# A graph layer on one core: loads moved to ScalarE's queue, eight columns gathered by the sync engine, scatters one group later

## The chip, the core and the metric

The kernel runs on one core of a Trainium2 chip. The core has five instruction streams that run side by side and meet at semaphores: TensorE (PE, matmuls), VectorE (DVE), ScalarE (ACT), GpSimd (POOL) and the sync engine (SP), which only issues transfers. Transfers are carried by 16 DMA engines that all streams share. The metric is the device time of one execution in microseconds (us), median over runs.

## What is computed

One message-passing layer over 100,000 nodes with 128 features each and 25,000 edges sorted by destination, followed by a residual and a layer norm:

```python
src, dst = edge_indices[:, 0], edge_indices[:, 1]
edge_input = concatenate([x[src], x[dst]], axis=-1)
h = relu(edge_input @ msg_w1 + msg_b1)
message = h @ msg_w2 + msg_b2
messages = segment_sum(message, dst, num_segments=100000)
u = relu(concatenate([x, messages], axis=-1) @ upd_w1 + upd_b1)
out = layernorm(x + u @ upd_w2 + upd_b2)
```

## The kernel before

**Tiling.** The nodes are cut into 49 groups of 2048 rows (`NODES`, 16 rows of x in each of 128 partitions, 1 MB) and the edges into 49 groups of 512 (`EDGES`, four columns of 128 edges). Step t of the main loop, t = 0 to 49, works on node group t and on edge group t-1. Every engine has its own hand-written sequence of instructions for a step; the order is fixed in the code, and there is no scheduler.

**Nodes.** A node group is loaded into `node_x` (a ring of `RING` = 4), turned on PE, split by ACT and DVE into a high and a low part, multiplied by the weights (`node_pre`), passed through a relu on ACT (`node_relu`, four times a step), multiplied by `w_out` (`rows_out`), and added to x on DVE (`residual`), which writes `node_z`. ACT and DVE normalise it one to two steps later. ACT marks its part with `act_normed`, DVE with `dve_normed`, and SP then stores the group (`store`, semaphore `z_stored`).

**Edges.** Each edge group needs the rows x[src] and x[dst], four columns of 128 rows each, in `src_x` and `dst_x` (rings of `AHEAD` = 8). POOL fetches a column with one indirect DMA (`gather_rows`, L870). The messages of one destination are summed by a scan on DVE (L713), which reads flags `same` that say whether an edge has the destination of the one before it. The updated destination rows in `edge_z` overwrite rows of the output: POOL scatters them with four indirect DMAs a group (`scatter`, L896). A scatter of group g may only run once node group g+1 is stored, so it waits for `z_stored` of that store, and for `dve_normed`.

**POOL's order.** For g = 0 to 48: gather the four src columns of g, the four dst columns of g, then scatter group g-`LATE`, with `LATE` = 6. The last `LATE` groups are scattered after the loop.

**SP's order.** In iteration t SP loads node group t+3 (`load_x`, L262, waits for a slot of the ring), loads the flags of group t+2 (`load_same`, L268), gathers some rows one by one, and stores node group t-2. The rows are the src column 3 of every sixth group (`BY_ROW`: 8, 14, 20, 26, 32, 38), which POOL then leaves out: `gather_by_row` reads 20 or 24 row numbers into registers (L285, one TENSOR_LOAD) and issues one 512-byte DMA for each (L289), a sixth of the column an iteration (`BY_ROW_STEPS`). The short last column of group 48 is fetched in the same way, in src and in dst, in iterations 42 to 45.

**ACT's order around the change.** Near the end of step t: four normalising blocks (L568), `message_bias` (L579), `node_relu` of quarter 3 (L550), two more normalising blocks, and then the first copy of step t+1 (L542) and `edge_relu` (L556).

Of the kernel before, what the change touches and what calls it, by code (L numbers as in the profile page):

```python
# [21 lines left out]
AHEAD = 8  # L22
LATE = 6
EPS = 1e-5
# [4 lines left out]

BY_ROW_STEPS = (24, 20, 24, 20, 20, 20)  # L30
BY_ROW_LAST = 42

# [7 lines left out]
def gnn_resnorm(nc, x, src, dst, msg_w1, msg_b1, msg_w2, msg_b2, upd_w1, upd_b1, upd_w2, upd_b2, out):  # L40
# [17 lines left out]
    assert 0 < REST_ROWS <= 2 * BY_ROW_STEPS[1] and sum(BY_ROW_STEPS) == P  # L58
    BY_ROW = [g for g in range(AHEAD, GROUPS - 2 * len(BY_ROW_STEPS) + 2, len(BY_ROW_STEPS))]
    assert BY_ROW[-1] <= BY_ROW_LAST and BY_ROW_LAST + 4 < GROUPS - 1  # L60
# [35 lines left out]
    with ExitStack() as ctx:  # L96
# [69 lines left out]
        def early(tile, q, n, dt):  # L166
# [24 lines left out]
            sem(n) for n in ("lists_f", "lists_turned", "tables_made", "flags_made"))  # L191
        x_in, z_stored, same_in = sems("x_in", RING), sems("z_stored", RING), sems("same_in", RING)
        all_in, falls_made, falls_max, falls_added, unsorted_made = (
# [62 lines left out]
        def _(sp):  # L256
# [6 lines left out]

            def load_same(g):
                q = g % RING
                wait(sp, sum_done, g - RING + 1)
                row = goes_on[EDGES * g:EDGES * (g + 1)].rearrange("(a w) -> a w", a=1).partition_broadcast(P)
                sp.dma_start(same[:, q, :], row).then_inc(same_in[q], 16)  # L268

            def store(t):  # L270
                q = t % RING
                sp.wait_ge(act_normed, t + 1)
                sp.wait_ge(dve_normed, t + 1)
                if t == 0:
# [8 lines left out]

            def rows_by_row(to, c, what, first, n, done):
                _, index = nc.values_load_multi_w_load_instructions(  # L285
                    list_rows[c % P:c % P + 1, c // P, what, first:first + n], engines=[mybir.EngineType.SP],
                    min_val=0, max_val=N - 1, skip_runtime_bounds_check_because="it is the number of a row of x")
                for p in range(n):
                    sp.dma_start(to[first + p:first + p + 1, :], x[bass.ds(index[p], 1), :]).then_inc(done, 16)  # L289

            def gather_by_row(t):
                for k, g in enumerate(BY_ROW):
                    part = t - (g - len(BY_ROW_STEPS))
                    if 0 <= part < len(BY_ROW_STEPS):
                        if part == 0:

                            sp.wait_ge(turned, turn_place[g - AHEAD + 1, "src"] + 1)
                        rows_by_row(src_x[:, g % AHEAD, QUAD - 1, :], QUAD * g + QUAD - 1, SRC,
                                    sum(BY_ROW_STEPS[:part]), BY_ROW_STEPS[part], src_by_row[k % 2])
                part, g = t - BY_ROW_LAST, GROUPS - 1  # L300
                if 0 <= part < 4:
                    if part == 0:
                        sp.wait_ge(turned, turn_place[g - AHEAD + 1, "src"] + 1)
                    if part == 2:
                        sp.wait_ge(z_done, out_place[g - AHEAD + 1, "edge"] + 1)
                    to, what = (src_x, SRC) if part < 2 else (dst_x, DST)
                    half = REST_ROWS // 2
                    rows_by_row(to[:, g % AHEAD, QUAD - 1, :], COLS - 1, what, part % 2 * half,
                                REST_ROWS - half if part % 2 else half, rest_by_row)

# [41 lines left out]
            with nc.allow_non_contiguous_dma(reason="one destination a group"):  # L352
                sp.dma_start(last_dst[:, :], dst_pad[1:E_PAD + 1].rearrange("(a g w) -> a g w", a=1, w=EDGES)[:, :, EDGES - 1]).then_inc(last_dst_in, 16)
            sp.wait_ge(goes_on_out, 16)
            load_same(0)
            load_same(1)
            load_x(2)
            sp.wait_ge(lists_in, 16 * 6)
            for t in range(STEPS + 2):
                if has_nodes(t + 3):  # L360
                    load_x(t + 3)
                if 2 <= t + 2 < GROUPS:
                    load_same(t + 2)
                gather_by_row(t)
                if has_nodes(t - 2):
                    store(t - 2)
# [162 lines left out]
        def _(act):  # L529
            def copy_turned(t, what):  # L530
# [11 lines left out]
                act.activation(to, turned_ps[:, place % 2, :], ACT.Copy).then_inc(turn_copied, 1)  # L542

            def node_relu(t, k):
                act.wait_ge(pre_done, NQ * t + k + 1)

                before = (t, k - 2) if k >= 2 else (t - 1, k + 2)
                if before in out_place:
                    act.wait_ge(out_done, out_place[before] + 1)
                act.activation(node_u[:, k % 2, :], pre_ps[:, k % 2, :], ACT.Relu, bias=b_u[:, :]).then_inc(u_done, 1)  # L550
# [41 lines left out]
            def step(t):  # L592
# [32 lines left out]
                if edges:  # L625
                    message_bias(t)
                if nodes:
                    node_relu(t, 3)
# [18 lines left out]
        def _(dve):  # L647
# [60 lines left out]
            def sum_edges(t):  # L708
                g = t - 1
                dve.wait_ge(m_done, t)  # L710
                dve.wait_ge(same_in[g % RING], 16 * (g // RING + 1))
                wait(dve, sum_done, g)
# [322 lines left out]
```

## Time and profile before

| | |
|---|---|
| median of 3 runs | 748.49 us (747.43 to 748.52) |
| the profiled execution, its own time | 746.71 us |
| its span in the profile | 745.1 us |
| PE busy | 696.6 us (93%) |
| DVE busy | 686.3 us (92%) |
| ACT busy | 652.9 us (88%) |
| POOL busy | 560.3 us (75%) |
| granted TensorE clock | full from the second of 40 slices to the 38th |
| DMA | 148.41 MB, mean 199 GB/s |

The profile comes from one execution. Its span of 745.1 us is what the hardware recorded on the core, its own time of 746.71 us also holds what lies around the span. Busy shares are means over the whole span. POOL's count leaves out the gap of 0.30 us that stands ahead of each of its indirect DMAs, so it is to be read with the idle time of its rows.

### The profile page before, as it was taken

How to read it: one execution, taken by the hardware profiler on the slowest of the kernel's cores; microseconds unless marked ns; L12 is line 12 of the kernel's file. 1: busy time of each engine (PE TensorE's matmuls, PEld its weight loads, DVE VectorE, ACT ScalarE, POOL GpSimd, SP SyncE). 2: the span in 40 equal slices, each digit the busy share in tenths (PEclk: the TensorE clock that was granted, in tenths of full speed). 3: DMA queues.
4: the chain of work that ended last, by engine and by line, in shares of the span. 5: the costliest groups of instructions: out<-in, count | busy, mean ns of one | idle time of the engine just before them, and what ended most of it. 6: DMA issues, size and time to landing. Idle time of an engine off the chain costs nothing. (4 is left out here: it accounts for less than half of the span.)

```text
span 745.1 us, 17282 instructions
## 1 busy us (share of the span) xinstructions
PE 696.6 (93%) x4521; PEld 580.5 (78%) x4521; DVE 686.3 (92%) x1505; ACT 652.9 (88%) x1429; POOL 560.3 (75%) x591
## 2 busy tenths in 40 slices
PE   2999999999999999999999999999999999999930
PEld 1788888888888888888888888888888888888720
DVE  4799999999999999999999999999999999999940
ACT  1699999999999999999999999999999999999850
POOL 6777677777777777777777777777777777777776
PEclk9999999999999999999999999999999999999975
DMA  6847656656765665576566557546759655744341
GB/s 163 297 130 219 226 173 231 229 176 205 232 197 173 207 233 193 172 245 216 172 228 222 185 196 244 198 169 219 243 174 340 213 197 180 239 157 164 109 157 41
DMA packets 46259, 148.41 MB, mean 199 GB/s; under 512 B 15536, under 2 KB 24274, under 8 KB 33619
## 3 DMA queue, kind: packets, MB, share of 16 engines
q1 hardware_dynamic: 25489, 110.80, 42.1%
q0 software_dynamic: 18560, 36.49, 16.6%
q8 instruction: 37, 0.61, 0.4%
q14 instruction: 61, 0.50, 0.2%
q10 hardware_dynamic: 2112, 0.01, 0.2%
HBM read 84.71 MB, written 64.30 MB: 200 GB/s over the span
## 5 line engine op out<-in xcount | busy, mean ns | idle before, releaser
L568 ACT ACTIVATE node_z<-node_z,shift,scale 128x128 f32<-128x128 f32 x735 | 302.9, 487 | 0.0
L896 POOL DMA_INDIRECT out<-edge_z,out_t x196 | 192.8, 983 | 62.9 <-issue 60.7
L870 POOL DMA_INDIRECT dst_x<-in_x,dst_t x187 | 176.8, 946 | 57.0 <-issue 54.6
L870 POOL DMA_INDIRECT src_x<-in_x,src_t x181 | 174.0, 961 | 55.2 <-issue 51.2
L437 PEld LDWEIGHTS out_ps<-w_out,node_u 128*128 128x128 f32 x1568 | 206.8, 192 | 6.8 <-ACT node_u L550 0.7
L437 PE MATMUL out_ps<-w_out,node_u 128*128 128x128 f32 x1568 | 206.8, 275 | 0.1
L674 DVE BATCH_NORM_STATS2 stats<-node_z 128x6 f32<-128x256 f32 x392 | 149.7, 423 | 1.8
L653 DVE TENSOR_TENSOR node_xT<-turned_ps,node_xT 128x512 fp32r<-128x512 f32 x196 | 134.4, 685 | 9.4 <-ACT node_xT L542 3.1
L550 ACT ACTIVATE node_u<-pre_ps,b_u 128x512 f32<-128x512 f32 x196 | 133.7, 682 | 3.4 <-PE pre_ps L405 3.1
L669 DVE TENSOR_TENSOR node_z<-out_ps,node_x 128x512 f32<-128x512 f32 x196 | 133.1, 679 | 2.1 <-PE out_ps L437 1.9
L542 ACT ACTIVATE node_xT<-turned_ps 128x512 fp32r<-128x512 f32 x196 | 114.8, 586 | 8.4 <-PE turned_ps L397 8.4
L397 PE MATMUL turned_ps<-ident,node_x 128*128 128x128 f32 x784 | 118.1, 274 | 0.0
L402 PE MATMUL pre_ps<-node_xT,upd_parts 128*128 128x512 f32 x196 | 113.9, 581 | 0.0
L397 PEld LDWEIGHTS turned_ps<-ident,node_x 128*128 128x128 f32 x784 | 97.0, 141 | 16.6
L424 PE MATMUL out_ps<-b_parts,ones 128*128 128x512 bf16 x245 | 93.9, 383 | 0.0
L405 PE MATMUL pre_ps<-node_xT,upd_parts 128*128 128x512 f32 x196 | 82.6, 421 | 0.2 <-DVE node_xT L653 0.2
L403 PE MATMUL pre_ps<-node_xT,upd_parts 128*128 128x512 f32 x196 | 77.1, 393 | 0.0
L713 DVE TENSOR_TENSOR_SCAN summed<-same,summed,edge_ps 128x512 f32<-128x512 bf16 x48 | 60.7, 1264 | 2.1 <-ACT edge_ps L579 2.1
L556 ACT ACTIVATE edge_u<-edge_pre,b_u 128x512 f32<-128x512 f32 x49 | 35.5, 724 | 30.1 <-DVE edge_pre L721 28.9
L694 DVE TENSOR_SCALAR edge_z<-edge_z,scale,shift 128x128 f32<-128x128 f32 x196 | 60.1, 359 | 0.0
L437 PE MATMUL out_ps<-w_out,edge_u 128*128 128x128 f32 x392 | 52.4, 277 | 4.1 <-ACT edge_u L556 4.1
L405 PEld LDWEIGHTS pre_ps<-node_xT,upd_parts 128*128 128x128 f32 x196 | 36.8, 188 | 22.7 <-DVE node_xT L653 16.4
(95 smaller groups left out, 964.8 us busy)
## 6 DMA issues: line engine op xcount, KB each, us to landing
node_x<-in_x SPq DMA_DIRECT2D x49, 1024.0 KB
out<-node_z SPq DMA_DIRECT2D x48, 1024.0 KB, 5.1
src_x<-in_x SPq DMA_DIRECT2D x808, 0.5 KB
same<-goes_on SPq DMA_DIRECT2D x49, 128.0 KB
out<-edge_z,out_t POOLq DMA_INDIRECT x196
dst_x<-in_x,dst_t POOLq DMA_INDIRECT x187
src_x<-in_x,src_t POOLq DMA_INDIRECT x181
out<-node_z SPq DMA_DIRECT2D x1, 832.0 KB
```

The costliest lines, as they stand in the source:

```text
L397: c = pe.transpose(turned_ps[:, bank, j * P:(j + 1) * P], rows[:, q, first + j, :], ident[:, :])
L402: pe.matmul(to, weight[LOW], xT[:, HIGH, :], start=start, stop=False)
L405: return pe.matmul(to, weight[HIGH], xT[:, LOW, :], start=False, stop=stop)
L437: y = pe.matmul(out_ps[:, bank, j * P:(j + 1) * P], u[:, j * P:(j + 1) * P], w_out[:, :], start=False, stop=(j == QUAD - 1), skip_group_ch ...
L542: act.activation(to, turned_ps[:, place % 2, :], ACT.Copy).then_inc(turn_copied, 1)
L550: act.activation(node_u[:, k % 2, :], pre_ps[:, k % 2, :], ACT.Relu, bias=b_u[:, :]).then_inc(u_done, 1)
L568: scaled = act.activation(z, z, ACT.Identity, bias=shift[:, t % 2, b:b + 1], scale=scale[:, t % 2, b:b + 1])
L653: dve.tensor_tensor(to[:, LOW, :], turned_ps[:, place % 2, :], to[:, HIGH, :], ALU.subtract).then_inc(low_made, 1)
L669: dve.tensor_tensor(z, out_ps[:, place % 2, :].rearrange("p (j f) -> p j f", j=QUAD), rows, ALU.add).then_inc(z_done, 1)
L674: s = dve.bn_stats(stats[:, t % 2, b0 + j:b0 + j + 2, :].rearrange("p b s -> p (b s)"), z[:, j:j + 2, :].rearrange("p b f -> p f b"))
L870: pool.indirect_dma_start(to[:, j, :], None, x[:, :], bass.IndirectOffsetOnAxis(ap=index[:, c + j:c + j + 1], axis=0)).then_inc(done, 16)
L896: pool.indirect_dma_start(out[:, :], bass.IndirectOffsetOnAxis(ap=index[:, j:j + 1], axis=0), rows[:, j, :], None, bounds_check=N - 1, oob ...
```

## The change

1. **Loads.** `load_x` and `load_same` go from SP to ACT. ACT issues them in step t between `message_bias` and `node_relu` of quarter 3: node group t+3 in every step, and the flags of two groups with one transfer in every second step (`same_in` has two semaphores instead of four). In step 0 ACT also waits for the flags to be in memory. The loads of node groups 0, 1 and 2 stay on SP.
2. **Rows by SP.** `BY_ROW_STEPS` has five parts (28, 24, 28, 24, 24) instead of six, and `BY_ROW` is every fifth group: 8, 13, 18, 23, 28, 33, 38, 43. POOL leaves out eight columns instead of six (and, as before, one src and one dst column of group 48).
3. **SP's order.** An iteration now issues its rows, waits for `act_normed` and `dve_normed` (`normed`), reads the row numbers of the next iteration, and then stores.
4. **`LATE` = 7**: POOL scatters group g-7 after the gathers of g, and seven groups after the loop.

The core of the diff:

```diff
-LATE = 6
+LATE = 7
...
-BY_ROW_STEPS = (24, 20, 24, 20, 20, 20)
-BY_ROW_LAST = 42
+BY_ROW_STEPS = (28, 24, 28, 24, 24)
+BY_ROW_LAST = 43
...
-    BY_ROW = [g for g in range(AHEAD, GROUPS - 2 * len(BY_ROW_STEPS) + 2, len(BY_ROW_STEPS))]
+    BY_ROW = [g for g in range(len(BY_ROW_STEPS) + 3, BY_ROW_LAST + 1, len(BY_ROW_STEPS))]
...
-            sp.wait_ge(goes_on_out, 16)
-            load_same(0)
-            load_same(1)
             load_x(2)
             sp.wait_ge(lists_in, 16 * 6)
+            rows = numbers_of(0)
             for t in range(STEPS + 2):
-                if has_nodes(t + 3):
-                    load_x(t + 3)
-                if 2 <= t + 2 < GROUPS:
-                    load_same(t + 2)
-                gather_by_row(t)
+                gather_by_row(rows)
+                if has_nodes(t - 2):
+                    normed(t - 2)
+                rows = numbers_of(t + 1)
                 if has_nodes(t - 2):
                     store(t - 2)
...
+            def load_x(t):
+                q = t % RING
+                if t >= RING:
+                    act.wait_ge(z_done, out_place[t - RING, 3] + 1)
+                rows = x[first_node(t):first_node(t) + NODES, :].rearrange("(p j) f -> p j f", j=ROWS)
+                act.dma_start(node_x[:, q], rows).then_inc(x_in[q], 16)
+
+            def load_same(g):
+
+                q, n = g % RING, min(2, GROUPS - g)
+                wait(act, sum_done, g - RING + 2)
+                row = goes_on[EDGES * g:EDGES * (g + n)].rearrange("(a w) -> a w", a=1).partition_broadcast(P)
+                act.dma_start(same[:, q:q + n, :].rearrange("p g w -> p (g w)"), row).then_inc(same_in[q // 2], 16)
...
                 if edges:
                     message_bias(t)
+                if t == 0:
+                    act.wait_ge(goes_on_out, 16)
+                    load_same(0)
+                if has_nodes(t + 3):
+                    load_x(t + 3)
+                if (t + 1) % 2 == 0 and 2 <= t + 1 < GROUPS:
+                    load_same(t + 1)
                 if nodes:
                     node_relu(t, 3)
```

**On POOL, where the first scatter stands.** Before, it follows the gathers of group 6:

```order
L870 DMA dst_x<-in_x,dst_t 128x128 x4
L901 TENSOR_LOAD far [waits dve_normed,z_stored1,any_far_made,tables_made]
L917 COMPARE_AND_BRANCH
L896 DMA out<-edge_z,out_t 100000x128 x4
L917 UNCONDITIONAL_BRANCH
L921 DMA kept_rows<-edge_z 128x512
L922 DMA kept_index<-out_t 128x4
L919 UNCONDITIONAL_BRANCH
L870 DMA src_x<-in_x,src_t 128x128 x4
L870 DMA dst_x<-in_x,dst_t 128x128 x4
```

In the changed kernel, where the same code has other line numbers, it follows those of group 7:

```order
L894 DMA src_x<-in_x,src_t 128x128 x4
L894 DMA dst_x<-in_x,dst_t 128x128 x4
L925 TENSOR_LOAD far [waits dve_normed,z_stored1,any_far_made,tables_made]
L941 COMPARE_AND_BRANCH
L920 DMA out<-edge_z,out_t 100000x128 x4
L941 UNCONDITIONAL_BRANCH
L945 DMA kept_rows<-edge_z 128x512
L946 DMA kept_index<-out_t 128x4
L943 UNCONDITIONAL_BRANCH
L894 DMA src_x<-in_x,src_t 128x128 [waits turned]
```

The wait for the store of node group 1 (`z_stored1`) has moved behind eight more gathers; the branch around `kept_rows` and `kept_index` (not taken with these inputs) is the same.

**On ACT, the end of a step.** Before, between the normalising blocks and the relu stands `message_bias` alone:

```order
L568 ACTIVATE node_z<-node_z,shift,scale 128x128 [waits shift_done]
L568 ACTIVATE node_z<-node_z,shift,scale 128x128 x3
L579 ACTIVATE edge_ps<-edge_ps,b_fold 128x512 [waits m_pre]
L550 ACTIVATE node_u<-pre_ps,b_u 128x512 [waits out_done,pre_done]
L568 ACTIVATE node_z<-node_z,shift,scale 128x128 [waits shift_done]
```

In the changed kernel, in a step with an odd number:

```order
L585 ACTIVATE node_z<-node_z,shift,scale 128x128 [waits shift_done]
L585 ACTIVATE node_z<-node_z,shift,scale 128x128 x3
L596 ACTIVATE edge_ps<-edge_ps,b_fold 128x512 [waits m_pre]
L552 DMA node_x<-in_x 128x2048 [waits z_done]
L559 DMA same<-goes_on 128x1024
L567 ACTIVATE node_u<-pre_ps,b_u 128x512 [waits out_done,pre_done]
L585 ACTIVATE node_z<-node_z,shift,scale 128x128 [waits shift_done]
```

Two DMA issues have come in ahead of the relu; in a step with an even number it is the first of them alone.

**On SP, the boundary between two iterations.** Before:

```order
L289 DMA src_x<-in_x 1x128
L282 DMA out<-node_z 128x2048 [waits dve_normed,act_normed]
L262 DMA node_x<-in_x 128x2048 [waits z_done]
L268 DMA same<-goes_on 128x512 [waits sum_done]
L285 TENSOR_LOAD list_rows
L289 ISA
```

In the changed kernel:

```order
L288 DMA src_x<-in_x 1x128
L281 TENSOR_LOAD list_rows [waits dve_normed,act_normed]
L278 DMA out<-node_z 128x2048
L288 ISA
```

The two loads are gone, and the read of the row numbers stands between the wait for the normalised group and its store.

## Rows read from the trace of the kernel before

**Rows 1.** The page, costliest groups: name xcount | busy us, mean ns | idle us before, releaser.

```profile
L896 POOL DMA_INDIRECT out<-edge_z,out_t x196 | 192.8, 983 | 62.9 <-issue 60.7
L870 POOL DMA_INDIRECT dst_x<-in_x,dst_t x187 | 176.8, 946 | 57.0 <-issue 54.6
L870 POOL DMA_INDIRECT src_x<-in_x,src_t x181 | 174.0, 961 | 55.2 <-issue 51.2
```

**Rows 2.** Stretches: us, then PE, PEld, DVE, ACT, POOL busy (instructions), PEclk, DMA share, GB/s.

```profile
306.00:406.00 100.00, 100.00 (x651) 83.54 (x650) 98.05 (x215) 93.82 (x208) 76.18 (x79) 1.00 0.60 202
```

**Rows 3.** Timeline of POOL, first scatters: start, us, instruction [idle before <-releaser].

```profile
76.08 1.00 POOL L896 DMA_INDIRECT out<-edge_z,out_t  x1 [2.02 <-issue]
...
92.69 1.03 POOL L896 DMA_INDIRECT out<-edge_z,out_t  x1 [1.70 <-issue]
```

**Rows 4.** Line L282, the store issued at 70.0: who waited, and its landing.

```profile
L282 SPq DMA_DIRECT2D out<-node_z x1: 372/372/372, 70.0 to 70.0; - x1
...
  POOL out L896: 2.0, 1
...
DMA to landing us min/median/max: 4.7/4.7/4.7
```

**Rows 5.** Timeline of POOL, first scatter of group 47 and the last scatter.

```profile
732.88 0.97 POOL L896 DMA_INDIRECT out<-edge_z,out_t  x1 [0.30 <-issue]
...
741.80 0.97 POOL L896 DMA_INDIRECT out<-edge_z,out_t  x1 [0.30 <-issue]
```

**Rows 6.** The chain that ended last, the last store: start, us, what.

```profile
721.25 3.92 DMA out<-node_z
```

**Rows 7.** Timeline of DVE, the scans of steps 45 to 48.

```profile
659.81 1.26 DVE L713 TENSOR_TENSOR_SCAN summed<-same,summed,edge_ps 128x512 f32<-128x512 bf16 x1
...
674.51 1.26 DVE L713 TENSOR_TENSOR_SCAN summed<-same,summed,edge_ps 128x512 f32<-128x512 bf16 x1
...
688.58 1.27 DVE L713 TENSOR_TENSOR_SCAN summed<-same,summed,edge_ps 128x512 f32<-128x512 bf16 x1
...
703.40 1.26 DVE L713 TENSOR_TENSOR_SCAN summed<-same,summed,edge_ps 128x512 f32<-128x512 bf16 x1
```

**Rows 8.** Waits: who waited for whom: us in total, times, longest.

```profile
PE turned_ps L397 <- DMA dst_x<-in_x,dst_t: 1.6, 3, 0.7
```

**Rows 9.** Timeline of ACT in a steady step.

```profile
302.16 1.65 ACT L568 ACTIVATE node_z<-node_z,shift,scale 128x128 f32<-128x128 f32 x4
...
306.70 0.64 ACT L579 ACTIVATE edge_ps<-edge_ps,b_fold 128x512 f32<-128x512 f32 x1
307.27 0.68 ACT L550 ACTIVATE node_u<-pre_ps,b_u 128x512 f32<-128x512 f32 x1
...
309.81 0.72 ACT L556 ACTIVATE edge_u<-edge_pre,b_u 128x512 f32<-128x512 f32 x1 [0.61 <-DVE edge_pre L721]
```

**Rows 10.** Timeline of PE in the same step: the matmuls that read this relu.

```profile
308.34 1.05 PE L437 MATMUL out_ps<-w_out,node_u 128*128 128x128 f32 x8
```

**Rows 11.** Line L549 on ACT's sequencer: duration ns min/median/max, first and last start.

```profile
L549 ACTq EVENT_SEMAPHORE  x1: 17/17/17, 306.5 to 306.5; - x1
```

**Rows 12.** Timeline of SP's DMA issues in a steady iteration.

```profile
299.96 0.38 SPq L282 DMA_DIRECT2D out<-node_z  x1
300.40 0.42 SPq L262 DMA_DIRECT2D node_x<-in_x  x1
300.87 0.91 SPq L268 DMA_DIRECT2D same<-goes_on  x1
305.46 10.12 SPq L289 DMA_DIRECT2D src_x<-in_x  x24
315.68 0.38 SPq L282 DMA_DIRECT2D out<-node_z  x1
```

**Rows 13.** Line L285, the read of row numbers: duration ns min/median/max.

```profile
L285 SPq TENSOR_LOAD <-list_rows x40: 1389/3235/3865, 43.8 to 649.9; - x40
```

**Rows 14.** Line L268, the issue of the flags' load, from 60 to 700 us.

```profile
L268 SPq DMA_DIRECT2D same<-goes_on x43: 347/964/2966, 71.8 to 661.1; - x43
```

More of the change, by code:

```diff
@@ L191, in gnn_resnorm @@
             sem(n) for n in ("lists_f", "lists_turned", "tables_made", "flags_made"))
-        x_in, z_stored, same_in = sems("x_in", RING), sems("z_stored", RING), sems("same_in", RING)
+        x_in, z_stored, same_in = sems("x_in", RING), sems("z_stored", RING), sems("same_in", RING // 2)
         all_in, falls_made, falls_max, falls_added, unsorted_made = (
@@ L262, in load_x, with normed @@
                 sp.dma_start(node_x[:, q], rows).then_inc(x_in[q], 16)
[L264 to L268, printed above, removed]
+            def normed(t):
+                sp.wait_ge(act_normed, t + 1)
+                sp.wait_ge(dve_normed, t + 1)
             def store(t):
                 q = t % RING
-                sp.wait_ge(act_normed, t + 1)
-                sp.wait_ge(dve_normed, t + 1)
                 if t == 0:
@@ L282, in store, with load_numbers @@
                 sp.dma_start(rows, node_z[:, q]).then_inc(z_stored[q], 16)
-            def rows_by_row(to, c, what, first, n, done):
+            def load_numbers(c, what, first, n):
                 _, index = nc.values_load_multi_w_load_instructions(
@@ L287, in rows_by_row, with numbers_of @@
                     min_val=0, max_val=N - 1, skip_runtime_bounds_check_because="it is the number of a row of x")
-                for p in range(n):
-                    sp.dma_start(to[first + p:first + p + 1, :], x[bass.ds(index[p], 1), :]).then_inc(done, 16)
-            def gather_by_row(t):
+                return index
+            def rows_by_row(to, index, first, done):
+                for p, i in enumerate(index):
+                    sp.dma_start(to[first + p:first + p + 1, :], x[bass.ds(i, 1), :]).then_inc(done, 16)
+            def numbers_of(t):
                 for k, g in enumerate(BY_ROW):
@@ L294, in gather_by_row @@
                     if 0 <= part < len(BY_ROW_STEPS):
[L295 to L299, printed above, removed]
+                        first = sum(BY_ROW_STEPS[:part])
+                        index = load_numbers(QUAD * g + QUAD - 1, SRC, first, BY_ROW_STEPS[part])
+                        return src_x[:, g % AHEAD, QUAD - 1, :], index, first, src_by_row[k % 2], g if part == 0 else None, "src"
                 part, g = t - BY_ROW_LAST, GROUPS - 1
                 if 0 <= part < 4:
[L302 to L306, printed above, removed]
-                    half = REST_ROWS // 2
-                    rows_by_row(to[:, g % AHEAD, QUAD - 1, :], COLS - 1, what, part % 2 * half,
-                                REST_ROWS - half if part % 2 else half, rest_by_row)
+                    half = REST_ROWS // 2
+                    to, what, name = (src_x, SRC, "src") if part < 2 else (dst_x, DST, "dst")
+                    index = load_numbers(COLS - 1, what, part % 2 * half, REST_ROWS - half if part % 2 else half)
+                    return to[:, g % AHEAD, QUAD - 1, :], index, part % 2 * half, rest_by_row, g if part % 2 == 0 else None, name
+                return None
+            def gather_by_row(rows):
+                if rows is None:
+                    return
+                to, index, first, done, new, name = rows
+                if new is not None and new >= AHEAD and name == "src":
+                    sp.wait_ge(turned, turn_place[new - AHEAD + 1, "src"] + 1)
+                if new is not None and name == "dst":
+                    sp.wait_ge(z_done, out_place[new - AHEAD + 1, "edge"] + 1)
+                rows_by_row(to, index, first, done)
             def lists(name):
@@ L710, in sum_edges @@
                 dve.wait_ge(m_done, t)
-                dve.wait_ge(same_in[g % RING], 16 * (g // RING + 1))
+                dve.wait_ge(same_in[g % RING // 2], 16 * (g // RING + 1))
                 wait(dve, sum_done, g)
```

## The prediction, made before the changed kernel was run

> **What bounds the kernel now.** I read three views in this order. First the page's costliest groups for POOL [rows 1]: its 564 indirect DMAs cost 192.8 + 176.8 + 174.0 us and the gaps ahead of them 62.9 + 57.0 + 55.2 us, together 718.7 of a span of 745.1. POOL is never idle but for the fixed gap of 0.30, with two exceptions below. Its price for one src column is therefore (174.0 + 55.2) / 181 = 1.27 us, and for one scatter (192.8 + 62.9) / 196 = 1.30. POOL also ends last: the first scatter of group 47 starts at 732.88 and the last scatter at 741.80 [rows 5], while the last store has landed by 721.25 + 3.92 = 725.17 [rows 6].
>
> Second, the stretches [rows 2]: in steady state PE is busy for 100 of 100 us, DVE for 98.05, ACT for 93.82. So there are two lines of work at about the same speed. The compute loop goes at PE's pace, and POOL goes beside it. Third, where they meet: the scans come every 14.08 us (two of them 674.51 and 688.58) but the steps around these take 14.70 and 14.82 [rows 7], and PE waited three times for gathered dst rows [rows 8]. At the end POOL has become so late that it holds up compute by 0.6 + 0.75 = 1.4 us. From the landing of the last store on, POOL still has 7.7 us to go until it starts on group 47, which is the first that needs that store. So the end is POOL's by 7.7 us, less a start-up that the first scatter shows: store 1 was issued at 70.0 and landed 4.7 later [rows 4], and the scatter began at 76.08 [rows 3], 1.3 us behind. What is left is 6.4 us.
>
> **POOL: what goes.** Two more columns are left out (eight instead of six): 2 x 1.27 = 2.5 us. They lie on the path, since POOL has no other idle time. The two exceptions are the first two scatters: 2.02 and 1.70 us idle instead of 0.30 [rows 3], and the profile puts the first to the store of group 1 [rows 4]. With LATE at 7, eight gathers (10 us) stand ahead of each first, and both stores will have landed: (2.02 - 0.30) + (1.70 - 0.30) = 3.1 us. The work that LATE moves behind the loop is not new, POOL does the same scatters in another order: 0 us for itself. It brings the last gathers forward by one group of scatters, 4 x 1.30 = 5.2 us, and with the 5.6 below by 10.8 us. PE's waits for gathers then go, and the last store lands some 1.4 us earlier, near 723.8.
>
> Sum on POOL: 2.5 + 3.1 = 5.6 us, to a span of 745.1 - 5.6 = **739.5**. Group 47 would start at 732.88 - 5.6 = 727.3.
>
> **Compute is next.** From the start of group 47 to the end of the span are 745.1 - 732.88 = 12.2 us. With the store's landing at 723.8 and 1.3 of start-up, compute alone would allow 723.8 + 1.3 + 12.2 = 737.3. So compute may lose only 2.2 us before it sets the end, 0.045 us a step over 48 steps, and 7.8 us (0.16 a step) use up the whole gain. That makes ACT's new issues the item that decides.
>
> **ACT: what comes.** Two kinds of issue in steps 0 to 45: node x every step, flags every second. The trace shows both only on SP: 0.42 us for x [rows 12], and for the flags 0.35 at the least, 0.96 in the median, 2.97 at the most [rows 14]; 0.05 lies between two issues (300.40 + 0.42 to 300.87). What is queued behind them on ACT is the relu of quarter 3, for which PE waits. The place is step 20: `message_bias` starts at 306.70, the relu at 307.27 and ends at 307.95 [rows 9], and PE first reads it at 308.34 [rows 10]. So 0.39 us of delay are free there. ACT's sequencer runs ahead of its engine: the wait that belongs to the relu was passed at 306.5, before `message_bias` began [rows 11]. So the issues can start by 306.70 and run under it.
> - x alone: 306.70 + 0.42 + 0.05 = 307.17, before 307.27: 0 us.
> - x and flags at 0.35: 307.57, 0.30 late, less than 0.39: 0 us on PE. This is the lower bound and the value I take. On SP the slow issues of flags are those that follow a store and a load at once, and on ACT the queue is idle for a step before.
> - Flags at 0.96: 308.18, 0.91 late, 0.52 on PE in every second step.
> - Upper bound, if ACT issued only when `message_bias` is done (307.34): x ends at 307.81 (0.54 late, 0.15 on PE), x and flags at their quickest at 308.21 (0.94 late, 0.55 on PE): 0.35 us a step, 16.8 us in 48 steps.
>
> ACT's two semaphore waits for these loads ask for work of a step ago and cost nothing. The delay does not pile up, since ACT idles 0.61 us a little later in each step [rows 9]. In step 0 ACT waits once for the flags to be in memory; I have no row for it, and even 1 us would lie inside the 2.2. The loads start up to 10 us later than before, but more than two steps (28 us) before use; I count 0 for that, and for an earlier end none, since PE never waited for x.
>
> **SP: what changes.** An iteration before: 15.7 us from store to store with 24 rows [rows 12], more than the 14.08 of a step, so SP was always behind: group 18's normalising was done at 302.16 + 1.65 = 303.8 [rows 9], and the store that followed came at 315.68, 11.9 us later, with nobody waiting. After: 28 rows at 10.12 / 24 = 0.42 are 11.8, the read of numbers 1.4 to 3.9 [rows 13], the store 0.4: 13.6 to 16.1 with 28 rows, 11.9 to 14.4 with 24, a mean of 12.6 to 15.1 over five. The read was slow right behind three large issues, which the new order avoids, so I take the lower end: SP keeps up and stores some 10 us earlier than before. The stores of the last three iterations have no rows ahead of them. Behind the new read on SP stands only the store, whose readers (DVE a step and more later, POOL four steps later) have slack: 0 us.
>
> **The rivals.**
> 1. *ACT's issues cost PE time, and the kernel gets slower.* The flags' issue takes its median of 0.96 us on ACT too. Then 24 steps lose 0.52 each, 12.5 us, and compute sets the end: 737.3 + 12.5 = 749.8. It decides against the change from 7.8 us of loss on, that is from 0.33 us on each issue of flags that shows. For it: the median on SP, and that x on ACT is now issued about 1 us behind a store of 1 MB. Against it: rows 11 and ACT's idle queue. The bound above gives 737.3 + 16.8 = 754.1.
> The Trainium skill, page "DMA: Bandwidth & Descriptors", section "Queues, rings and completion order", says that SP and ACT each own a row of rings on the same 16 engines but not a descriptor generator of their own. By that rule the delay would belong to what is in flight on the core and not to SP's queue, and this rival would be what happens; no row of this trace shows ACT issuing in the loop, so it stays open.
> 2. *The stalls come back in another place.* POOL, now 5.6 us quicker, meets stores that SP issues late because a read of row numbers takes 3.2 to 3.9 us. For it: the two stalls before were of this kind. Against it: one group more of lag is worth a step. If it takes back all 3.1 us, 742.6.
> 3. *A part of ACT's delay shows* (0.05 to 0.15 us a step, 2.4 to 7.2 us): 739.7 to 744.5.
>
> **How the numbers follow.** The profiled execution took 746.71 us with a span of 745.1, so 1.6 lie around the span, and it was 1.8 us below the median of 748.49. The forecast is 739.5 + 1.6 + 1.8 = **742.9**. Rival 1 gives 753.2 (bound 757.5), rival 2 746.0, rival 3 743.1 to 747.9. Chances: forecast 0.55, rival 1 0.27, rival 2 0.06, rival 3 0.12. About 0.2% (1.5 us) is what a measurement of this kernel can tell from no change, so faster means below 747.0. Forecast, rival 2 and most of rival 3 lie there: 0.67; a rest of rival 3 and the low edge of rival 1, around the point where loss and gain cancel, make 0.07 for the same; 0.26 slower. The range runs from 741.4, a little gain more than summed and the spread of runs, to 753.5, which takes in rival 1 but not its bound.
>
> **What would show each step right or wrong.** On POOL: 179 src gathers instead of 181, no gap over 0.5 us at the first scatters, last scatter near 736.2. On DVE: scans 14.08 us apart in odd and even steps alike; if every second one is longer by 0.2 us or more, it is rival 1. On ACT: the two DMA issues beside `message_bias`, the flags' below 0.6 us, and the relu no later than 0.4 us behind its place of now. On PE: no wait for dst rows at the end. On SP: reads of row numbers below 2 us and a wait for ACT in nearly every iteration. The forecast is wrong if the chain at the end leads through the last store rather than through POOL's scatters alone.

## The result and the profile after

The changed kernel takes 741.8 us (median of six runs, 741.0 to 742.3) where the kernel before takes 748.5 on the same chip (six runs, 746.5 to 749.1). The ratio is 0.9915 [0.9902, 0.9928], a gain of 6.4 us in 748.5. The forecast was 742.9. The profiled execution took 741.8 us with a span of 740.2 (forecast 739.5).

**POOL.** The page of the changed kernel, engines and costliest groups (busy, mean ns of one, idle just before and what ended most of it); they answer to [rows 1]:

```profile
span 740.2 us, 17949 instructions
L920 POOL DMA_INDIRECT out<-edge_z,out_t  x196 | 192.8, 984 | 59.8 <-issue 58.3
L894 POOL DMA_INDIRECT dst_x<-in_x,dst_t  x187 | 177.3, 948 | 57.0 <-issue 54.9
L894 POOL DMA_INDIRECT src_x<-in_x,src_t  x179 | 172.2, 962 | 54.6 <-issue 52.8
```

Two src gathers less, and the idle time falls from 175.1 to 171.4 us: 3.7, of which 0.6 belong to the two gathers and 3.1 to the first two scatters. POOL's timeline, where each row is start, duration, operation and in brackets the idle time ahead; they answer to [rows 3] and [rows 5]:

```profile
84.57 1.01 POOL L920 DMA_INDIRECT out<-edge_z,out_t  x1 [0.30 <-issue]
...
98.64 1.00 POOL L920 DMA_INDIRECT out<-edge_z,out_t  x1 [0.30 <-issue]
...
727.98 0.97 POOL L920 DMA_INDIRECT out<-edge_z,out_t  x1 [0.30 <-issue]
...
736.89 0.97 POOL L920 DMA_INDIRECT out<-edge_z,out_t  x1 [0.30 <-issue]
```

The first scatters of groups 0 and 1 (at 84.57 and 98.64) start after the fixed 0.30 now, and after the first of all no indirect DMA of the program has a gap of more than 0.32 us ahead of it. Group 47 starts at 727.98, 4.9 earlier than at 732.88, and the last scatter at 736.89 instead of 741.80. So POOL still sets the end, but compute is close. The chain of waits of the changed kernel has the last store here:

```profile
721.41 3.94 DMA out<-node_z
```

It lands at 725.35. Group 47 starts 2.6 us later, and before it was 7.7.

**ACT and SP.** ACT's timeline in an odd step in steady state. "ACTq" is its queue of issues, which starts them while the engine computes:

```profile
401.56 1.64 ACT L585 ACTIVATE node_z<-node_z,shift,scale 128x128 f32<-128x128 f32 x4
...
405.89 0.34 ACTq L552 DMA_DIRECT2D node_x<-in_x  x1
406.08 0.64 ACT L596 ACTIVATE edge_ps<-edge_ps,b_fold 128x512 f32<-128x512 f32 x1
406.27 0.44 ACTq L559 DMA_DIRECT2D same<-goes_on  x1
406.81 0.69 ACT L567 ACTIVATE node_u<-pre_ps,b_u 128x512 f32<-128x512 f32 x1
```

Both issues are over by 406.71, 0.10 ahead of the relu (L567). x takes 0.34 and the flags 0.44. They are hidden. SP's timeline in the same stretch, rows by row number (L288) and stores (L278); it answers to [rows 12]:

```profile
395.98 0.37 SPq L278 DMA_DIRECT2D out<-node_z  x1
396.54 11.06 SPq L288 DMA_DIRECT2D src_x<-in_x  x24
409.58 0.38 SPq L278 DMA_DIRECT2D out<-node_z  x1
410.15 12.28 SPq L288 DMA_DIRECT2D src_x<-in_x  x28
...
465.83 0.37 SPq L278 DMA_DIRECT2D out<-node_z  x1
```

The five iterations from 395.98 to 465.83 take 13.97 us each on average. The 15.7 read before was one iteration of 24 rows; the six of the kernel before from 299.96 to 386.35, with 20 and 24 rows, took 14.40 each, still more than a step. SP is still behind: ACT's half of this normalising ends at 401.56 + 1.64 = 403.20 and the store comes at 409.58, 6.4 us later (before 11.9). Note how far it stands from ACT's issues: the store at 395.98 is 9.9 us ahead of the x at 405.89, and the next comes 3.3 us behind the flags. The experiments show that this distance matters.

**One long step.** DVE's scans, one a step; they answer to [rows 7]:

```profile
646.52 1.27 DVE L737 TENSOR_TENSOR_SCAN summed<-same,summed,edge_ps 128x512 f32<-128x512 bf16 x1
660.61 1.27 DVE L737 TENSOR_TENSOR_SCAN summed<-same,summed,edge_ps 128x512 f32<-128x512 bf16 x1
675.33 1.26 DVE L737 TENSOR_TENSOR_SCAN summed<-same,summed,edge_ps 128x512 f32<-128x512 bf16 x1
689.41 1.27 DVE L737 TENSOR_TENSOR_SCAN summed<-same,summed,edge_ps 128x512 f32<-128x512 bf16 x1
```

They come 14.09, 14.72 and 14.08 apart. SP, ACT and PE at the long one:

```profile
658.20 0.38 SPq L278 DMA_DIRECT2D out<-node_z  x1
...
659.42 0.34 ACTq L552 DMA_DIRECT2D node_x<-in_x  x1
...
659.80 1.29 ACTq L559 DMA_DIRECT2D same<-goes_on  x1
...
661.19 0.69 ACT L567 ACTIVATE node_u<-pre_ps,b_u 128x512 f32<-128x512 f32 x1 [0.93 <-issue]
...
661.93 1.16 PE L440 MATMUL out_ps<-w_out,node_u 128*128 128x128 f32 x8 [0.73 <-ACT node_u L567]
```

Here SP has no rows left to issue, so its store comes 1.2 us ahead of ACT's x. The flags' issue takes 1.29 us instead of 0.44, the relu waits 0.93 for it, and PE waits 0.73 for the relu. This is rival 1's mechanism, in the one step with both issues where a store stands that close. In the even step before it, a store stands 1.16 us ahead of ACT's x at 645.3, no flags follow, x takes 0.33 and the step 14.09.

### The profile page after: what moved, and what is told of

It is laid out like the page before. It is cut to its first block and busy times, and to the rows that moved or that the text cites. A ratio compares the mean times of both kernels' runs of the same rounds, so it can differ in the third digit from the quotient of the medians.

```text
span 740.2 us, 17949 instructions
## 1 busy us (share of the span) xinstructions
PE 692.2 (94%) x4440; PEld 580.1 (78%) x4521; DVE 686.2 (93%) x1505; ACT 654.4 (88%) x1429; POOL 559.2 (76%) x589
## 5 line engine op out<-in xcount | busy, mean ns | idle before, releaser
L894 POOL DMA_INDIRECT src_x<-in_x,src_t x179 | 172.2, 962 | 54.6 <-issue 52.8
L567 ACT ACTIVATE node_u<-pre_ps,b_u 128x512 f32<-128x512 f32 x196 | 133.9, 683 | 7.6 <-PE pre_ps L408 3.7
L427 PE MATMUL out_ps<-b_parts,ones 128*128 128x512 bf16 x164 | 62.9, 384 | 0.0
L408 PEld LDWEIGHTS pre_ps<-node_xT,upd_parts 128*128 128x128 f32 x196 | 37.0, 189 | 22.3 <-DVE node_xT L677 15.7
```

The costliest lines, as they stand in the source:

```text
L408: return pe.matmul(to, weight[HIGH], xT[:, LOW, :], start=False, stop=stop)
L894: pool.indirect_dma_start(to[:, j, :], None, x[:, :], bass.IndirectOffsetOnAxis(ap=index[:, c + j:c + j + 1], axis=0)).then_inc(done, 16)
```

## The experiments

Two theories went in. **Theory A** is the forecast's: POOL sets the end, and ACT's issues are hidden because ACT's queue is idle ahead of them. **Theory B** is that the issues are hidden only because SP is busy and late: the flags' issue is slow whenever a store of SP stands shortly ahead, whichever queue issues the flags. The kernel before was measured again with every set of runs, so each ratio is against it on the same chip; between sets its median went from 748.1 to 749.6 us, so kernels of different sets are compared by their ratios.

**One group less of lag**, on the changed kernel:

```diff
-LATE = 7
+LATE = 6
```

> The changed kernel with LATE back at 6 and all else kept. Theory A (POOL sets the end, and LATE removed its two idle waits ahead of the first scatters): in the changed kernel the store of group 1 is issued at 70.7 us, so it lands near 75.4, and the first scatter would start near 76.7 instead of following at once: 2.3 us idle at the first and some again at the second, about 3 us in sum. The span goes from 740.2 to about 743 and the time to about 744.7. Rival (what LATE brings is the earlier last gathers, and PE's waits for them): the idle time on POOL stays under 1 us and the time stays within 0.7 us of the changed kernel's 741.8.

Measured 746.2 us, ratio 0.9975 [0.9963, 0.9988], span 743.0. POOL's timeline has the stall back at the first scatter of group 0:

```profile
73.80 0.94 POOL L894 DMA_INDIRECT dst_x<-in_x,dst_t  x1 [0.30 <-issue]
...
77.82 1.00 POOL L920 DMA_INDIRECT out<-edge_z,out_t  x1 [3.08 <-issue]
```

One gap of 3.08 instead of two of 2.02 and 1.70, that is 2.8 over the fixed 0.30, and the span is 2.8 longer than the changed kernel's. In this execution the sum held; its split over two groups didn't. But the twelve runs spread from 744.4 to 748.7, and the profiled one (744.56) is among the quickest: the two ratios are 0.0060 or 4.5 us apart, of which the gap explains 2.8. Even the quick execution has one step of 15.00 us, in which the flags' issue took this long with SP's last store 10 us back:

```profile
433.91 1.60 ACTq L559 DMA_DIRECT2D same<-goes_on  x1
```

What slowed it is open. A second slow step, at 660, is the one that the changed kernel has too.

**Only the lag**, on the kernel before:

```diff
-LATE = 6
+LATE = 7
```

> The kernel before with LATE = 7 and nothing else. Theory A: POOL loses the two idle times of 2.02 and 1.70 us, 3.1 us in sum, and the time goes from 748.5 to about 745.4, the steps of 14.7 and 14.8 us near the end become 14.1. Rival (POOL's idle time comes back at later scatters since SP stores late): the gaps move to other scatters and the time stays above 747.5.

Measured 744.2 us, ratio 0.9942 [0.9930, 0.9954]: 4.3 us gained by the times and, with a span of 742.7, 2.4 by the spans of the profiles, around the 3.1 of the two gaps. So the lag alone brings more than half of the 6.4 us of the whole change. The gaps at the first scatters are gone, and one of 0.95 is left ahead of group 47. The kernel also shows how late the old SP loop is. A row of DVE's timeline:

```profile
446.08 0.69 DVE L669 TENSOR_TENSOR node_z<-out_ps,node_x 128x512 f32<-128x512 f32 x1 [2.09 <-DMA out<-node_z]
```

DVE waits for a store of SP to leave its buffer, three times between 350 and 460 us, and steps of 14.6 to 16.1 follow. In the changed kernel, whose SP iterations are shorter, DVE waits for no store at all.

**Six columns again, the rest of the change kept**, so that POOL takes its old work back and SP's rows fall to 20 or 24 an iteration:

```diff
-BY_ROW_STEPS = (28, 24, 28, 24, 24)
-BY_ROW_LAST = 43
+BY_ROW_STEPS = (24, 20, 24, 20, 20, 20)
+BY_ROW_LAST = 42
...
```

> The changed kernel with the six columns of before (parts of 24, 20, 24, 20, 20, 20 rows), so that SP has 21 rows a step instead of 26. Theory A1 (only POOL's work counts): two more gathers of 1.27 us, the time is 741.8 + 2.5 = 744.3 us. Theory B (the delay of SP protects ACT): in the changed kernel SP is behind, its store comes 10 us ahead of ACT's next issues and the flags' issue takes 0.44 us; in the one step where the store came 1.2 us ahead (659.8 us) the flags' issue took 1.29 us and the scans stood 14.72 us apart instead of 14.08. With fewer rows SP keeps up, its stores stand 1 to 2 us ahead of ACT's issues in nearly all steps, and each of the 22 odd steps loses 0.65 us: 14 us, of which the 1.3 us that compute has to spare go off; the time is about 754 us, scans 14.7 and 14.1 us apart in turn.

Measured 752.9 us, ratio 1.0065 [1.0048, 1.0081]: slower than the kernel before. This told the theories apart. With less to issue SP catches up, waits for the normalising, and its store falls just ahead of ACT's issues. SP's and ACT's timeline in an odd step:

```profile
412.06 0.38 SPq L278 DMA_DIRECT2D out<-node_z  x1
...
413.09 0.33 ACTq L552 DMA_DIRECT2D node_x<-in_x  x1
413.29 0.64 ACT L596 ACTIVATE edge_ps<-edge_ps,b_fold 128x512 f32<-128x512 f32 x1
413.47 1.31 ACTq L559 DMA_DIRECT2D same<-goes_on  x1
414.88 0.69 ACT L567 ACTIVATE node_u<-pre_ps,b_u 128x512 f32<-128x512 f32 x1 [0.95 <-issue]
```

and all its issues of flags in the view of one line (shortest, median and longest in ns, first and last start in us):

```profile
L559 ACTq DMA_DIRECT2D same<-goes_on x25: 333/1275/1382, 25.1 to 699.4; - x25
```

The scans at 400.22, 414.28, 429.00, 443.08 and 457.74 are 14.06 apart in even steps and 14.7 in odd ones. Steps of 14.7 make compute set the end, and POOL has gaps of 3.99 and 5.48 us ahead of groups 46 and 47. The Trainium skill, page "DMA: Bandwidth & Descriptors", section "Queues, rings and completion order", says that SP and ACT each own a row of rings on the same 16 engines, but no DMA engine and no descriptor generator of their own. This run agrees with it as far as ACT's issue costs 1.28 us in the median behind a store that SP issued. Whether the generator holds the issue up or what is in flight on the engines, no run here tells.

**Eight columns without the move to ACT**, on the kernel before:

```diff
-LATE = 6
+LATE = 7
...
-BY_ROW_STEPS = (24, 20, 24, 20, 20, 20)
-BY_ROW_LAST = 42
+BY_ROW_STEPS = (28, 24, 28, 24, 24)
+BY_ROW_LAST = 43
...
```

> The kernel before with LATE = 7 and the eight columns, but with the loads of x and of the flags left on SP and SP's old order. Theory A: SP cannot carry it. An iteration was 14.4 us long for 21.3 rows; 4.3 more rows at 0.42 us make it 16.2, 2.1 us over a step, over 40 steps some 80 us behind, of which the rings allow 20 to 30; the time rises to 780 to 810 us, with DVE waiting for stores and PE for x. Rival (SP had slack that its waits hide, and moving the loads to ACT is not what allows the eight columns): at most 745 us.

Measured 818.8 us, ratio 1.0940 [1.0918, 1.0962]. SP needs 15.1 to 17.9 us an iteration, and DVE waits for its stores 33 times in the loop. The waits view:

```profile
DVE node_z L669 <- DMA out<-node_z: 70.3, 33, 3.7
```

Beside the kernel with the lag alone (0.9942) the two columns cost 75 us here. This kernel lacks the move to ACT and also SP's new order; the next one has the move and, on SP, the old order of store and read.

**SP's store ahead of the read of row numbers**, on the changed kernel:

```diff
-                rows = numbers_of(t + 1)
                 if has_nodes(t - 2):
                     store(t - 2)
+                rows = numbers_of(t + 1)
```

> The changed kernel with SP's store ahead of the read of row numbers instead of behind it. In the changed kernel the read takes 1.73 us in the median and an iteration of SP 13.97 us on average (395.98 to 465.83 us, five of them), just under the 14.08 of a step. Theory A (the read is slow because large transfers were issued right ahead of it): behind the store alone it takes 2.2 to 3.2 us, an iteration 14.5 to 15.4, SP falls behind by 0.4 to 1.3 us a step, 16 to 52 us in all, DVE begins to wait for stores and the time is 745 to 770 us. Rival (the read was slow because of the loads of x and flags, which are on ACT now): it stays below 2 us and the time is 741.8.

Measured 779.4 us, ratio 1.0389 [1.0364, 1.0413], above all that was expected. SP's read of numbers, first in the changed kernel, then here, in the same view:

```profile
L281 SPq TENSOR_LOAD <-list_rows x44: 1383/1730/2087, 51.1 to 656.7; - x44
```

```profile
L281 SPq TENSOR_LOAD <-list_rows x44: 1804/3952/5257, 51.1 to 705.0; - x44
```

One read costs 2.2 us more behind the store. The rows, which now follow the read and not the store, take 0.42 us in the median, where those of the changed kernel, right behind the store, take 0.45. In sum most iterations go over 14.08 and DVE waits for stores (36.5 us, 17 waits). By the ratios the order inside SP's loop is worth 35 us (1.0389 against 0.9915), and the move to ACT 41 (1.0940 against 1.0389).

**The flags' issue moved away**, to the start of the even steps. First with six columns:

```diff
                     copy_turned(t, 0)
+                if t % 2 == 0 and 2 <= t < GROUPS:
+                    load_same(t)
...
-                if (t + 1) % 2 == 0 and 2 <= t + 1 < GROUPS:
-                    load_same(t + 1)
```

> Six columns on SP as in e3_six_columns (752.9 us, where the flags' issue took 1.28 us in the median and every odd step 14.7 us), but the flags are now issued by ACT at the start of a step, behind its first copy, where ACT idles 0.6 us for DVE's edge_pre anyway, and x stays where it was. Theory B (the 0.65 us of an odd step are the flags' issue ahead of the relu): all steps become 14.08 us, POOL sets the end again and the time is 741.8 + 2.5 = 744.3 us, with the scatters closed up. Rival (it is contention in the DMA engines from stores and loads that run together, not the issue on ACT): the steps stay at 14.7 and the time above 750.

Measured 745.0 us, ratio 0.9937 [0.9921, 0.9952], where six columns with both issues in one place had 1.0065: 9.6 us by the ratios, 7.9 between the medians of the two sets. All 25 issues of flags now take 0.33 to 0.35 us and the steps are back at 14.08:

```profile
L559 ACTq DMA_DIRECT2D same<-goes_on x25: 332/333/349, 26.2 to 690.0; - x25
```

The same with eight columns:

> The changed kernel (eight columns) with the flags' issue at the start of a step, as in e6. Theory A (POOL sets the end): the step of 14.72 us at 660 becomes 14.08 and compute ends some 0.7 us earlier, but the time stays at 741.8, within 0.5 us. Rival (compute already sets the end): 741.1 or less.

Measured 742.6 us, ratio 0.9905 [0.9892, 0.9919], the same as the changed kernel (0.9915 [0.9902, 0.9928]) within the intervals. The long step is gone, although at 660 the store stands 1.2 us ahead of ACT's x there too. Why nothing is gained is not shown by the profiled execution, for in it POOL did wait for the last store:

```profile
728.56 0.97 POOL L920 DMA_INDIRECT out<-edge_z,out_t  x1 [2.16 <-DMA out<-node_z]
```

Its first scan came at 41.80, where the changed kernel's came at 40.63, and its last step took 1.7 us more (last section), so compute set the end of this execution. The two ratios of this pair, 0.9937 and 0.9905, are 0.0032 or 2.4 us apart, which agrees with the 2.5 of two columns; with intervals of 0.0015 to each side and this wait in it, it is no sharp price.

**Four more src columns left out on POOL**, on the changed kernel. Nobody fetches those of groups 10, 20, 30 and 40, so this kernel does less work:

```diff
-        return g in BY_ROW and what == "src" or g == GROUPS - 1
+        return (g in BY_ROW or g in (10, 20, 30, 40)) and what == "src" or g == GROUPS - 1
```

> The changed kernel, in which POOL leaves out one src column each of groups 10, 20, 30 and 40 and nobody fetches it: PE reads what an earlier group left there, so part of the gathering is left out. It tells how far compute is behind POOL. POOL alone: four gathers of 1.27 us less, a span of 740.2 - 5.1 = 735.1 and a time of 736.7. Theory A (compute has 1 to 2 us to spare): the last store lands at 725.4 as before, group 47 follows 1 us later and 12.2 us are left from there: a span of 738.6 and a time of 740.2, with an idle time of 3 to 4 us on POOL ahead of group 47.

Measured 740.8 us (738.8 to 743.7), ratio 0.9889 [0.9868, 0.9909]. Four columns would be 5.1 us of POOL's time. By the ratios 1.9 were gained, and the profiled execution, the quickest of five, has a span of 737.2, 3.0 below the changed kernel's. The chain of waits and POOL's timeline:

```profile
720.12 3.92 DMA out<-node_z
```

```profile
721.53 0.97 POOL L920 DMA_INDIRECT out<-edge_z,out_t  x1 [0.31 <-issue]
724.92 0.97 POOL L920 DMA_INDIRECT out<-edge_z,out_t  x1 [2.41 <-DMA out<-node_z]
```

Compute sets the end: the store lands at 724.04, and group 47 starts 0.9 later. The limit of compute in this execution is therefore 737.2.

**Is it the flags, or the third transfer?** The six-column kernel with ACT's two issues exchanged:

```diff
+                if (t + 1) % 2 == 0 and 2 <= t + 1 < GROUPS:
+                    load_same(t + 1)
                 if has_nodes(t + 3):
                     load_x(t + 3)
-                if (t + 1) % 2 == 0 and 2 <= t + 1 < GROUPS:
-                    load_same(t + 1)
```

> e3_six_columns (six columns, SP on time) with the two issues of ACT swapped: flags, then x. In e3 the store on SP came 1 us ahead, x took 0.33 us and the flags behind it 1.28. Theory C (what is slow is the third large transfer of the core in a short time, whichever it is): now the flags take 0.33 to 0.45 and the x behind them about 1.2, in odd steps alone, and these stay at 14.7 us; about 753 us. Rival (the flags' transfer is slow by its form, one row for 128 partitions): the flags take 1.28 and x 0.33.

Measured 751.0 us in one run, beside 748.3 before, so it is the trace that answers. SP and ACT in an odd step:

```profile
122.50 0.37 SPq L278 DMA_DIRECT2D out<-node_z  x1
...
123.46 0.33 ACTq L559 DMA_DIRECT2D same<-goes_on  x1
123.66 0.64 ACT L596 ACTIVATE edge_ps<-edge_ps,b_fold 128x512 f32<-128x512 f32 x1
123.84 1.33 ACTq L552 DMA_DIRECT2D node_x<-in_x  x1
125.26 0.69 ACT L567 ACTIVATE node_u<-pre_ps,b_u 128x512 f32<-128x512 f32 x1 [0.96 <-issue]
```

Now x is the slow one and the flags take 0.33. It is not the one operation or the other, but whichever is the third large transfer that the core issues in a short time, SP's store counted. How close the two of ACT stand matters as well: with the flags 1.8 us behind x instead of 0.4, as in the two kernels with the flags apart, none was slow.

**SP's store moved behind its rows**, with six columns:

```diff
-                gather_by_row(rows)
                 if has_nodes(t - 2):
                     normed(t - 2)
+                gather_by_row(rows)
                 rows = numbers_of(t + 1)
```

> e3_six_columns with SP's wait for the normalised group ahead of its rows, so that the store comes behind the rows, about 10 us later, and ACT is as it was. Theory B (the distance of SP's store to ACT's issues makes the flags' issue slow): the store stands 4 us or more away from them, the flags' issue takes 0.45 us, all steps 14.08 us, and the time falls from 752.9 to that of POOL's work with six columns, 744.3 us (ratio to before 0.994). Rival (with SP on time something else slows the odd steps): no change, 752 to 754.

Measured 744.1 us, ratio 0.9948 [0.9934, 0.9962]. ACT's code is that of the kernel that took 752.9, and only SP's order differs: its stores are now 4.4 to 7.0 us ahead of ACT's x in all but two of the odd steps of the loop. In these two, at 575 and 603, the store stands 2.7 and 1.2 us ahead and the flags take 0.82 and 1.26. The median of the flags' issue falls from 1275 to 445 ns:

```profile
L559 ACTq DMA_DIRECT2D same<-goes_on x25: 332/445/1262, 25.3 to 688.1; - x25
```

The same order with eight columns:

> The changed kernel with the same order on SP as in e10. SP's iterations are as long as a step, so the order of wait and rows should matter little: 741.8 us (ratio 0.9915), within 0.7 us. If SP, which now starts its rows only when a group is normalised, falls further behind, DVE waits for stores: 744 or more. If the store's place helps in the last steps (the one of 14.72 us), up to 0.5 us less.

Measured 744.9 us, ratio 0.9964 [0.9950, 0.9977], worse than expected. With 24 or 28 rows the store drifts back to 1.1 to 3.8 us ahead of ACT's x. That gave a rough scale. In the five odd steps with the store 3.1 to 3.8 us ahead the flags took 0.45 to 0.47 us, in the four at 1.3 to 1.45 they took 1.08 to 1.25, and in the eleven between 1.7 and 2.75 they took anything from 0.46 to 1.13 without order (0.47 at 2.26, 1.13 at 2.36, 0.91 at 2.75). The distance is not all of it: a few issues were slow with the store far off, 1.60 us at 9.7 in the kernel with one group less of lag, 0.83 at 10.7 in the one with four columns left out, 0.78 at 5.1 and 0.70 at 6.6 in the one before this. Their cause is open.

**x in two halves**, on the changed kernel, to add one issue of half the size while SP is busy:

```diff
-                        pe.wait_ge(x_in[q], 16 * (t // RING + 1))
+                        pe.wait_ge(x_in[q], 32 * (t // RING + 1) - (16 if q < 3 else 0))
...
-                act.dma_start(node_x[:, q], rows).then_inc(x_in[q], 16)
+                for half in (slice(0, ROWS // 2), slice(ROWS // 2, ROWS)):
+                    act.dma_start(node_x[:, q, half], rows[:, half]).then_inc(x_in[q], 16)
```

> The changed kernel with x issued by ACT in two halves, one issue of about 0.38 us more in every step. It measures how much delay PE absorbs. In the changed kernel the relu comes 0.16 us later in odd steps than in even ones and the steps are equal. Theory A (0.39 us are free): even steps have the relu 0.1 to 0.2 us late and stay 14.08; odd ones have it 0.5 late and lose 0.1 to 0.2 us, 2 to 5 us in all, of which 1 to 2 are covered by POOL: 742.5 to 745 us. Rival (the free time is longer than the rows say, since PE's order can take up more): steps unchanged and 741.8. Rival (no free time is left): both kinds of steps longer by 0.3, 755.

Measured 781.9 us, ratio 1.0440 [1.0416, 1.0464], far outside. SP and ACT already at 84 us:

```profile
84.47 0.37 SPq L278 DMA_DIRECT2D out<-node_z  x1
...
85.28 0.34 ACTq L553 DMA_DIRECT2D node_x<-in_x  x1
85.47 0.65 ACT L597 ACTIVATE edge_ps<-edge_ps,b_fold 128x512 f32<-128x512 f32 x1
85.65 1.34 ACTq L553 DMA_DIRECT2D node_x<-in_x  x1
87.09 0.69 ACT L568 ACTIVATE node_u<-pre_ps,b_u 128x512 f32<-128x512 f32 x1 [0.97 <-issue]
```

PE waits for the relu in 43 steps, 38.8 us in all. The reading that fits: once compute is slowed a little, SP (13.97 us an iteration against 14.08 a step) is no longer behind, its store follows the normalising at once and falls mostly 0.5 to 1.3 us ahead of ACT's first issue, and then nearly every step is slow, the even ones too, since they now have a third large issue as well. By this reading the slow pattern keeps itself up. No run here isolates that feedback; it is read from the distances.

## Why the prediction was right, and where it was not

- **The time and its cause: right.** 742.9 forecast and 741.8 measured, span 739.5 and 740.2. POOL's two terms held: 2 x 1.27 = 2.5 us for the columns (the two kernels with the flags apart are 2.4 apart), and 3.1 for the two gaps, which are gone. The last scatter was forecast near 736.2 and starts at 736.89. The 0.7 between them lies in POOL's indirect DMAs, which take 1 to 2 ns more each in the mean (983 and 984, 946 and 948, 961 and 962). The forecast of the time also added 1.8 us, by which the profiled execution before lay under its median; the profiled execution after is its median, so this term came out at nothing, and it hid the 0.7.
- **ACT's issues at no cost: the number was right, the reason was not.** The flags took 0.44 where below 0.6 was asked, and the steps stayed at 14.08. The step "on SP the slow issues of flags are those that follow a store and a load at once, and on ACT the queue is idle for a step before" put the cost with SP's queue. The three kernels with six columns show that it goes with the core: same code on ACT, 1.28 us in the median with SP's store 1 us ahead and 0.45 with it 5 us ahead. The rule of the Trainium skill that the forecast weighed there, and rival 1 with it, pointed to the right place: the cost does not belong to SP's queue. What was missing in rival 1 was its condition: a store of SP within some 3 us ahead of ACT's two issues.
- **"SP keeps up and stores some 10 us earlier": this step failed.** The read of numbers was 1.73 us in the median, in the range given, but a row cost 0.44 to 0.46 us instead of 0.42 (11.06 for 24 and 12.28 for 28). The 0.42 had been read where the rows follow a read of numbers, and in the new order they follow the store at once. The time between the issues, some 0.3 us an iteration, was not in the sum. The iteration came to 13.97, near the middle of 12.6 to 15.1 and not at the lower end, SP stayed 6.4 us behind, and it waited for ACT in few iterations instead of nearly all. Two errors met here: had SP kept up, as forecast, its stores would have stood where they do with six columns, and the flags would have cost what rival 1 says. The forecast time came out through a lateness that it had denied.
- **"The last store lands some 1.4 us earlier, near 723.8": failed.** It landed at 725.35, where 725.17 was read before. PE's waits for gathered rows went, which is the 1.4, but the first scan came 0.9 us later in this execution (at 40.6; 38.8 to 41.8 among those profiled), and one step took 14.72, 0.6 too long; together these take back the 1.4 and 0.2 more. (In the last step PE waited 2.1 us for ACT's `dst_xT` where it had waited 1.2 before, but the last two scans are 11.5 us apart in both kernels.) So compute's margin was not 2.2 us but smaller. By the run with four columns left out, group 47 can start 0.9 behind the landing and the end comes 12.2 later: 725.35 + 0.9 + 12.2 = 738.5 for this execution, 1.7 under its span.
- **Rival 2** (the stalls come back elsewhere) did not happen. **Rival 3** (a part of ACT's delay shows): one step of 0.64 us, under POOL's cover.

No kernel of the experiments is clearly faster than the changed one with all the work done. The one with the flags apart is as fast (742.6) and does without the luck of SP's lateness: its flags took 0.33 us also where SP's store stood 1.2 us ahead of x.

## What to carry to other kernels

An issue of a DMA is cheap only for where it stands among the issues of *all* queues of the core: before moving one, list what the other queues issue within about 4 us ahead of it, and with what slack they run. Where a margin depends on another engine being late, freeing that engine can cost more than it gives; place the new issue where its own engine idles, or away from the others. And when a forecast has a rival with a real mechanism, ask for the condition under which it acts, and look in the trace whether that condition holds now and after the change.

## What the runs showed that I had not expected

- The cost of a large issue depends on the large transfers issued by other queues. On ACT x takes 0.33 us wherever it stands first, and the flags 0.4 us behind it take mostly 0.44 to 0.53 with no store of SP within 9 us, about 0.45 with one 3.1 to 3.8 ahead of x, and 1.2 to 1.4 with one about 1 us ahead. The second of three is not slow, the third is.
- SP's read of 24 to 28 numbers takes 1.7 us in the median when the store is issued behind it and 3.95 when it is issued ahead. A row takes 0.45 us in the median right behind the store and 0.42 behind a read.
- Splitting one load in two cost 39 us by the ratios, probably since the loop has two patterns, and the slow one keeps itself up.
- The granted clock in the last step. PE idles 2.1 us for `dst_xT` in it in thirteen of the fourteen profiles (1.2 in the kernel before). In six of the thirteen the clock then falls to the lower of its two levels (1.2 GHz), in seven, the changed kernel's among them, it does not. The stretch from 700 to 720 us (length; busy us of PE, PE's weight loads, DVE, ACT, POOL with their counts; granted clock, DMA share, GB/s), of the changed kernel and of the one with the flags apart:

```profile
700.00:720.00 20.00, 12.02 (x65) 8.40 (x64) 13.91 (x31) 16.35 (x38) 15.43 (x16) 1.00 0.41 152
```

```profile
700.00:720.00 20.00, 14.24 (x61) 9.24 (x60) 13.84 (x31) 14.50 (x33) 15.41 (x16) 0.83 0.41 152
```

In the second one the clock is 0.50 of full speed from 712 to 718 us. The last step took 13.3 us there and 11.5 in the changed kernel. What makes the clock fall in one execution and not in the other stays open.
